# New instruction orders, engine shares and PSUM bank homes for a two-layer cross-attention kernel, with blank matmuls at three places instead of six

**Profiler page.** The page is one execution under the profiler, slowest core; times in us unless marked ns, Lnnn a source line. Parts: engine busy times, 40 slices in busy tenths (PEclk is TensorE's granted clock), DMA queues, the critical chain, the costliest instruction groups (busy, mean ns, idle before and its releaser), DMA issues.

```text
span 130.3 us, 3015 instructions; the slowest of 8 cores (128.6 to 130.3 us)
## 1 busy us (share of the span) xinstructions
PE 121.3 (93%) x1163; PEld 103.8 (80%) x1163; DVE 89.2 (68%) x192; ACT 66.3 (51%) x130; POOL 65.9 (51%) x68
## 2 busy tenths in 40 slices
PE   5879999999989999999989789999999988989992
PEld 2258889998759978999958669999988878779981
DVE  0648998996489999798999976440001169899471
ACT  4039969977493486679515263520270120863620
POOL 7672899998939609599892604100000000688100
PEclk9999998888899999999999999999999999999999
DMA  2999887996000000000000000000000000000013
GB/s 95 190 307 248 203 248 199 286 314 273 13 0 0 5 0 0 3 5 0 0 5 0 5 0 0 0 0 5 0 0 0 0 3 5 0 0 5 15 35 111
DMA packets 4333, 8.40 MB, mean 64 GB/s; under 512 B 736, under 2 KB 1888, under 8 KB 4064
## 3 DMA queue, kind: packets, MB, share of 16 engines
q1 hardware_dynamic: 4176, 8.06, 21.4%
q10 hardware_dynamic: 144, 0.15, 0.4%
HBM read 7.69 MB, written 0.52 MB: 63 GB/s over the span
## 4 chain that ended last, share of the span: by engine, by line
PE 73%; DVE 14%; issue 4%; DMA 3%; ACT 2%; POOL 1%; SPq 0%; DVEq 0%
PE banks L437 22%; PE banks L453 13%; PE banks L467 11%; PE banks L483 9%; PE banks L506 6%; PE banks L493 5%; PE banks L407 4%; DVE rmax L849 3%; DMA tok_even<-in_x 3%; PE banks L519 2%; DVE prob L853 2%; DVE k_B L805 1%; DVE o L862 1%; DVE stats L913 1%; ACT q L615 1%
## 5 line engine op out<-in xcount | busy, mean ns | idle before, releaser
L1064 POOL TENSOR_TENSOR prob<-prob,rmax 128x512 f32<-128x512 f32 x15 | 16.8, 1128 | 30.7 <-DVE rmax L849 30.3
L650 ACT ACTIVATE prob<-banks 128x512 f32<-128x512 f32 x24 | 13.3, 598 | 9.1 <-PE banks L493 8.8
L849 DVE TENSOR_REDUCE rmax<-prob 128x8 f32<-128x512 f32 x24 | 15.9, 677 | 1.2 <-POOL prob L1058 1.2
L467 PE MATMUL banks<-w_M,prob 128*128 128x256 f32 x64 | 14.5, 379 | 0.0
L493 PE MATMUL banks<-consts,prob 128*128 128x128 f32 x96 | 13.9, 282 | 0.2 <-POOL prob L1064 0.2
L467 PEld LDWEIGHTS banks<-w_M,prob 128*128 128x128 f32 x64 | 11.9, 190 | 1.5
L667 ACT ACTIVATE prob<-banks,consts 128x256 f32<-128x256 f32 x16 | 6.5, 476 | 12.0 <-PE banks L437 12.0
L493 PEld LDWEIGHTS banks<-consts,prob 128*128 128x128 f32 x96 | 10.9, 143 | 1.7 <-DVE prob L853 0.5
L881 DVE TENSOR_TENSOR tok_odd<-banks,x_and_bias 128x256 f32<-128x256 f32 x4 | 1.7, 425 | 14.9 <-PE banks L467 14.9
L1058 POOL TENSOR_TENSOR prob<-prob,maskB_off 128x512 f32<-128x512 f32 x7 | 10.0, 1461 | 1.9 <-DVE prob L840 1.9
L527 PE MATMUL banks<-blank 128*128 128x512 bf16 x27 | 8.7, 463 | 1.3 <-POOL half L1009 1.3
(11 more groups left out here) (153 smaller groups left out, 290.5 us busy)
## 6 DMA issues: line engine op xcount, KB each, us to landing
w_M<-in_w_M SPq DMA_DIRECT2D x2, 1024.0 KB, 15.3
ctx_feat<-in_ctx_features SPq DMA_DIRECT2D x2, 256.0 KB, 8.0
w_B_kv<-in_w_B_kv SPq DMA_DIRECT2D x1, 512.0 KB, 8.0
z_ctx<-in_ctx SPq DMA_DIRECT2D x2, 256.0 KB, 11.9
out<-tok_even SPq DMA_DIRECT2D x4, 128.0 KB, 1.7
brow<-in_rows SPq DMA_DIRECT2D x1, 384.0 KB, 10.5
tok_even<-in_x SPq DMA_DIRECT2D x2, 128.0 KB, 3.5
w_A_q<-in_w_A_q SPq DMA_DIRECT2D x1, 256.0 KB, 5.4
```

The costliest lines, as they stand in the source:

```text
L467: last = nc.tensor.matmul(b[:, 0:H], g[u][:, m, k, t * P:(t + 1) * P], raw["M_2"][:, 2 * m + k, :], start=(m == 0 and k == 0), stop=(m == ...
L650: nc.scalar.activation(prob[u][:, r, :, :].rearrange("p n k -> p (n k)"), b, ACT.Exp).then_inc(exped[u][r], 1)
L849: nc.vector.tensor_reduce(rmax[u][:, r, :], by_row(u, r), AX.X, ALU.max).then_inc(piece_step[u][r], 1)
L1064: nc.gpsimd.tensor_tensor(p3, p3, rmax[u][:, r, :].unsqueeze(2).broadcast_to([P, BL * TILE, S]), ALU.subtract).then_inc(piece_step[u][r], 1)
```

**Old kernel.**

- time before: 132.39 us (132.19 to 132.43)
- the profiled execution's own time: 132.11 us
- its span, slowest core: 130.3 us (the cores 128.6 to 130.3)
- TensorE busy: 121.3 us, 93%
- VectorE busy: 89.2 us, 68%
- ScalarE busy: 66.3 us, 51%
- GpSimd busy: 65.9 us, 51%
- TensorE's part of the chain that ended last: 73%
- VectorE's part of it: 14%
- DMA: 8.40 MB, nearly all in the first 33 us

**Computes.**

```python
# A: self-attention on x
q, k, v = split(layernorm(x, ln1) @ w_qkv + b_qkv)
x = x + attention(q, k, v, ltor_mask) @ w_ao + b_ao
# B: cross-attention to the context
q = layernorm(x, ln2) @ w_q + b_q
k, v = split(ctx @ w_kv + b_kv)
x = x + attention(q, k, v, cross_mask) @ w_co + b_co
# M: MLP
x = x + gelu(layernorm(x, ln3) @ w1 + b1) @ w2 + b2
# C: second layer, cross-attention to the normalised context, gated
a = layernorm(ctx, gamma, beta)
out = attention(x @ Wq.T, a @ Wk.T, a @ Wv.T, boolean mask)
x = x + tanh(gate) * (out @ Wo.T)

def attention(q, k, v, mask):      # A and B
    s = (q @ k.T) / sqrt(16)
    s = s * mask - 10000 * (1 - mask)
    return softmax(s) @ v
```

**Change tried.** All four order tables and the bank table are replaced; no function changes. Steps keep their work, but some change engine. Subtractions of the row maximum on VectorE: nine before (A 0.0, 3.0, 1.1, 3.1; B 3.0, 2.0, 0.0, 2.1, 3.1), five after (A 1.1; B 2.0, 2.1, 0.1; C 1.1), the rest on GpSimd. Offset additions on VectorE: three before, five after. Evictions of keys and queries on VectorE: A.K0.0, A.Q0.0, B.K0.0, B.K0.1, C.Q1.0 before, A.Q1.0 and A.Q0.0 after, the rest on ScalarE. The low parts of the weights C_q and C_o go from GpSimd to VectorE, M.zTlo.0 the other way; M.zThi.1 goes to ScalarE, C.xT.0 and C.oT0.1 change to VectorE and C.xT.1 to ScalarE. On TensorE C.K0.0 moves from A's end to B's end, and the queries of C come between the last steps of the MLP. The blanks ahead of A.oT.0, B.oT.0 and C.S1.1 are dropped, those ahead of A.zT.0, A.Q1.0 and B.AO.1 stay. The third and fourth output store swap. The diff has the names only:

```diff
--- before.py
+++ after.py
@@ -38,66 +38,66 @@
 
 ORDERS = {engine: [(step[:-2], int(step[-1])) for step in steps.split()] for engine, steps in {
     "pe": """
-        A.zT.0 A.Q1.0 A.K0.0 A.K1.0 A.Q0.0 A.V.0 A.zT.1 A.S0.0 A.S1.0 B.K1.0 A.Q1.1 A.Q0.1 A.K0.1 B.K1.1 A.K1.1
-        B.V.1 B.V.0 A.S1.1 A.T2.0 A.T0.0 B.K0.1 A.T3.0 B.K0.0 A.T1.0 A.S0.1 A.V.1 A.O1.0 C.cT.0 A.O0.0 A.oT.0 A.T2.1
-        A.AO.0 A.T1.1 A.T3.1 A.T0.1 C.K0.0 A.O1.1 A.O0.1 C.K1.0 A.oT.1 C.cT.1 B.zT.0 A.AO.1 B.Q1.0 B.Q0.0 C.K1.1
-        C.K0.1 B.S1.0 B.S0.0 B.zT.1 C.V.1 B.Q0.1 B.Q1.1 C.V.0 B.T3.0 B.S0.1 B.S1.1 B.T2.0 B.T1.0 B.T0.0 B.O1.0
-        B.O0.0 B.oT.0 B.T1.1 B.T2.1 B.AO.0 B.T0.1 B.T3.1 B.O0.1 B.O1.1 M.zT.0 B.oT.1 B.AO.1 M.H0.0 M.H1.0 M.H2.0
-        M.zT.1 M.Y0.0 M.H3.0 M.H2.1 M.Y1.0 M.H0.1 M.H3.1 M.H1.1 M.Y0.1 M.Y2.0 M.Y1.1 M.Y3.0 M.Y2.1 C.xT.0 M.Y3.1
-        C.Q0.0 C.Q1.0 C.xT.1 C.S0.0 C.S1.0 C.Q1.1 C.Q0.1 C.S1.1 C.S0.1 C.T1.0 C.T2.0 C.T3.0 C.T0.0 C.O1.0 C.T3.1
-        C.O0.0 C.oT1.0 C.T1.1 C.T0.1 C.oT0.0 C.AO1.0 C.T2.1 C.O0.1 C.O1.1 C.oT0.1 C.AO0.0 C.oT1.1 C.AO0.1 C.AO1.1
+        A.zT.0 A.Q1.0 A.K0.0 A.K1.0 A.Q0.0 A.zT.1 A.V.0 A.S0.0 A.S1.0 B.V.0 A.Q1.1 A.K0.1 A.K1.1 A.Q0.1 A.V.1 B.K1.0
+        A.T3.0 A.S0.1 B.K0.0 A.S1.1 A.T2.0 A.T1.0 A.T0.0 A.O1.0 A.O0.0 B.K1.1 B.V.1 A.oT.0 A.T0.1 B.K0.1 A.T3.1
+        A.T1.1 A.AO.0 A.T2.1 C.cT.0 A.O0.1 A.O1.1 C.cT.1 A.oT.1 C.K1.0 B.zT.0 A.AO.1 B.Q0.0 B.Q1.0 C.K0.1 C.K1.1
+        B.S0.0 B.S1.0 B.zT.1 C.V.1 B.Q0.1 B.Q1.1 C.V.0 B.T1.0 B.S1.1 B.S0.1 B.T0.0 B.T2.0 B.T3.0 B.O0.0 B.O1.0
+        C.K0.0 B.oT.0 B.T2.1 B.AO.0 B.T3.1 B.T0.1 B.T1.1 B.O1.1 B.O0.1 M.zT.0 B.oT.1 B.AO.1 M.H2.0 M.H3.0 M.H0.0
+        M.zT.1 M.H1.0 M.Y0.0 M.H1.1 M.Y1.0 M.H0.1 M.H2.1 M.Y2.0 M.H3.1 M.Y3.0 M.Y0.1 C.xT.0 M.Y1.1 C.Q1.0 M.Y2.1
+        C.Q0.0 M.Y3.1 C.S1.0 C.xT.1 C.S0.0 C.Q0.1 C.Q1.1 C.T3.0 C.S1.1 C.T2.0 C.S0.1 C.T1.0 C.O1.0 C.T0.0 C.T3.1
+        C.O0.0 C.T2.1 C.oT1.0 C.T0.1 C.O1.1 C.T1.1 C.AO1.0 C.oT1.1 C.O0.1 C.oT0.0 C.AO1.1 C.oT0.1 C.AO0.0 C.AO0.1
     """,
     "act": """
-        G.tanh.0 A.zT.0 A.Q1.0 B.cThi.0 A.K1.0 W.B_kv.0 B.cThi.1 A.V.0 A.zT.1 B.K1.0 A.Q1.1 A.Q0.1 A.K0.1 W.C_k.0
-        A.K1.1 B.K1.1 B.V.1 B.V.0 A.T2.0 A.T0.0 W.M_1.0 W.C_q.0 A.T3.0 A.T1.0 W.C_v.0 A.V.1 C.cT.0 G.C_o.0 C.cThi.0
-        W.C_o.0 A.oT.0 A.T2.1 A.T1.1 A.T3.1 A.T0.1 C.K0.0 C.K1.0 A.oT.1 C.cT.1 B.zT.0 B.Q1.0 B.Q0.0 C.K1.1 C.K0.1
-        B.zT.1 C.V.1 B.Q0.1 B.Q1.1 C.V.0 B.T3.0 B.T2.0 B.T1.0 B.T0.0 B.oT.0 B.T1.1 B.T2.1 B.T0.1 B.T3.1 B.oT.1
-        M.H0.0 M.H1.0 M.H2.0 M.H3.0 M.H0.1 M.H1.1 M.H2.1 M.H3.1 C.xT.0 C.Q0.0 C.Q1.1 C.Q0.1 C.T1.0 C.T2.0 C.T3.0
-        C.T0.0 C.T3.1 C.oT1.0 C.T1.1 C.T0.1 C.oT0.0 C.T2.1 C.oT0.1 C.oT1.1
+        G.tanh.0 A.zT.0 A.K0.0 B.cThi.0 A.K1.0 W.B_kv.0 B.cThi.1 A.V.0 A.zT.1 B.V.0 A.Q1.1 A.K0.1 A.K1.1 W.C_v.0
+        W.C_k.0 A.Q0.1 B.K1.0 A.T3.0 A.V.1 B.K0.0 A.T2.0 A.T1.0 A.T0.0 W.C_q.0 W.M_1.0 G.C_o.0 B.K1.1 B.V.1 A.oT.0
+        A.T3.1 A.T0.1 B.K0.1 A.T1.1 A.T2.1 C.cT.0 C.cThi.0 W.C_o.0 C.cT.1 A.oT.1 C.K1.0 B.zT.0 B.Q0.0 B.Q1.0 C.K0.1
+        C.K1.1 B.zT.1 C.V.1 B.Q0.1 B.Q1.1 C.V.0 B.T1.0 B.T0.0 B.T2.0 B.T3.0 C.K0.0 B.oT.0 B.T2.1 B.T3.1 B.T0.1
+        B.T1.1 B.oT.1 M.H0.0 M.zThi.1 M.H1.0 M.H2.0 M.H3.0 M.H0.1 M.H1.1 M.H2.1 M.H3.1 C.Q1.0 C.Q0.0 C.xT.1 C.Q0.1
+        C.Q1.1 C.T3.0 C.T2.0 C.T1.0 C.T0.0 C.T3.1 C.T2.1 C.oT1.0 C.T0.1 C.T1.1 C.oT1.1 C.oT0.0
     """,
     "dve": """
-        A.ln.0 A.off.0 small.0 A.norm.0 A.ln.1 A.K0.0 A.norm.1 B.cTlo.0 A.Q0.0 W.B_kv1.0 C.ln.0 A.mask3.0 A.mask2.0
-        A.mask1.0 A.mask0.0 B.off.0 A.off0.0 A.max2.0 A.max1.0 A.max0.0 A.max3.0 A.sub0.0 A.sub3.0 A.mask3.1
-        A.mask2.1 A.off3.1 C.ln.1 C.norm.0 A.mask1.1 A.max2.1 A.mask0.1 A.O1.0 A.max1.1 A.O0.0 A.max0.1 A.max3.1
-        A.sub1.1 A.sub3.1 B.K0.0 A.AO.0 B.off.1 B.ln.0 B.K0.1 A.O1.1 A.O0.1 C.norm.1 B.norm.0 C.off.1 W.M_11.0
-        C.cThi.1 W.M_10.0 A.AO.1 C.off.0 B.ln.1 W.C_v0.0 B.norm.1 B.mask3.0 B.mask2.0 B.mask1.0 B.mask0.0 B.max3.0
-        B.sub3.0 B.max2.0 B.sub2.0 B.max1.0 B.max0.0 B.mask1.1 B.sub0.0 B.mask2.1 B.mask0.1 B.max1.1 B.O1.0 B.max2.1
-        B.O0.0 B.max0.1 B.sub2.1 B.mask3.1 B.off3.1 B.max3.1 B.sub3.1 B.AO.0 M.ln.0 B.O0.1 M.norm.0 B.O1.1 M.zT.0
-        M.zThi.0 M.zTlo.0 B.AO.1 M.ln.1 M.norm.1 M.zT.1 M.zThi.1 M.zTlo.1 M.Y3.0 C.xTlo.0 M.Y3.1 C.Q1.0 C.xT.1
-        C.xTlo.1 C.mask1.0 C.mask0.0 C.max1.0 C.mask2.0 C.mask3.0 C.max2.0 C.max3.0 C.mask3.1 C.max0.0 C.mask1.1
-        C.max3.1 C.mask0.1 C.max1.1 C.max0.1 C.mask2.1 C.O1.0 C.max2.1 C.O0.0 C.oT1lo.0 C.oT0lo.0 C.AO1.0 C.O0.1
-        C.O1.1 C.oT0lo.1 C.AO0.0 C.oT1lo.1 C.AO0.1 C.AO1.1
+        A.ln.0 A.off.0 small.0 A.norm.0 A.ln.1 A.Q1.0 A.norm.1 B.cTlo.0 A.Q0.0 W.B_kv0.0 C.ln.0 A.mask0.0 B.off.0
+        A.mask3.0 A.mask2.0 A.off2.0 A.mask1.0 A.off3.0 A.max3.0 B.off.1 A.max1.0 A.off0.0 A.max0.0 C.off.0 A.max2.0
+        C.ln.1 A.mask1.1 A.mask0.1 A.off0.1 A.mask3.1 C.off.1 A.max0.1 A.mask2.1 A.O1.0 A.O0.0 A.max3.1 A.max1.1
+        A.max2.1 A.sub1.1 W.M_10.0 C.norm.1 C.norm.0 A.AO.0 B.ln.0 A.O0.1 A.O1.1 B.norm.0 W.C_o0.0 W.M_11.0 C.cThi.1
+        W.C_q0.0 A.AO.1 B.ln.1 W.C_v0.0 B.norm.1 B.mask1.0 B.mask0.0 B.mask3.0 B.max1.0 B.mask2.0 B.max0.0 B.off2.0
+        B.max2.0 B.sub2.0 B.max3.0 B.mask2.1 B.mask0.1 B.mask1.1 B.mask3.1 B.max2.1 B.O0.0 B.O1.0 B.sub2.1 B.max3.1
+        B.max1.1 B.max0.1 B.sub0.1 B.AO.0 M.ln.0 B.O1.1 M.norm.0 B.O0.1 M.zT.0 M.zThi.0 B.AO.1 M.ln.1 M.norm.1
+        M.zT.1 M.zTlo.1 M.Y3.0 C.xT.0 C.xTlo.0 M.Y3.1 C.mask2.0 C.mask3.0 C.xTlo.1 C.max3.0 C.mask1.0 C.max2.0
+        C.mask0.0 C.max1.0 C.max0.0 C.mask3.1 C.max3.1 C.mask2.1 C.max2.1 C.mask0.1 C.max0.1 C.O1.0 C.mask1.1
+        C.max1.1 C.sub1.1 C.oT1lo.0 C.O1.1 C.O0.0 C.AO1.0 C.oT1lo.1 C.O0.1 C.oT0lo.0 C.oT0.1 C.oT0lo.1 C.AO0.0
+        C.AO1.1 C.AO0.1
     """,
     "pool": """
-        zero.B.0 zero.A.0 A.rstd.0 zero.B.1 zero.A.1 A.rstd.1 W.B_kv0.0 B.cTlo.1 A.res.1 A.res.0 A.off2.0 A.off1.0
-        A.off3.0 A.sub2.0 W.C_k0.0 A.sub1.0 C.rstd.0 A.off2.1 C.rstd.1 W.C_q0.0 A.off1.1 A.off0.1 A.sub2.1 C.cTlo.0
-        A.sub0.1 W.C_o0.0 B.res.0 B.rstd.0 C.cTlo.1 B.res.1 B.rstd.1 B.off3.0 B.off2.0 B.off1.0 B.off0.0 B.sub1.0
-        B.off1.1 B.off2.1 B.off0.1 B.sub1.1 B.sub0.1 M.res.0 M.rstd.0 M.res.1 M.rstd.1 C.sub1.0 C.sub2.0 C.sub3.0
-        C.sub0.0 C.sub3.1 C.sub1.1 C.sub0.1 C.sub2.1
+        zero.A.0 zero.B.0 A.rstd.0 zero.B.1 zero.A.1 A.rstd.1 W.B_kv1.0 B.cTlo.1 C.rstd.0 A.res.0 A.res.1 A.off1.0
+        A.sub3.0 A.sub1.0 W.C_k0.0 A.sub2.0 A.sub0.0 A.off1.1 A.off3.1 A.sub0.1 A.off2.1 A.sub3.1 C.rstd.1 A.sub2.1
+        B.res.0 B.rstd.0 C.cTlo.0 C.cTlo.1 B.res.1 B.rstd.1 B.off1.0 B.off0.0 B.sub1.0 B.off3.0 B.sub0.0 B.sub3.0
+        B.off2.1 B.off1.1 B.off3.1 B.off0.1 B.sub3.1 B.sub1.1 M.res.0 M.rstd.0 M.zTlo.0 M.res.1 M.rstd.1 C.sub3.0
+        C.sub2.0 C.sub1.0 C.sub0.0 C.sub3.1 C.sub2.1 C.sub0.1
     """,
 }.items()}
 
 
 HOMES = """
-    A.zT.0:0 A.Q1.0:1 A.K0.0:2 A.K1.0:3 A.Q0.0:4 A.V.0:5 A.zT.1:6 A.S0.0:70 A.S1.0:12 B.K1.0:3 A.Q1.1:4 A.Q0.1:5
-    A.K0.1:6 B.K1.1:2 A.K1.1:1 B.V.1:3 B.V.0:0 A.S1.1:47 A.T2.0:5 A.T0.0:6 B.K0.1:1 A.T3.0:2 B.K0.0:3 A.T1.0:0
-    A.S0.1:75 A.V.1:6 A.O1.0:4 C.cT.0:2 A.O0.0:0 A.oT.0:5 A.T2.1:7 A.AO.0:6 A.T1.1:4 A.T3.1:2 A.T0.1:0 C.K0.0:5
-    A.O1.1:7 A.O0.1:3 C.K1.0:4 A.oT.1:6 C.cT.1:2 B.zT.0:0 A.AO.1:5 B.Q1.0:1 B.Q0.0:7 C.K1.1:3 C.K0.1:4 B.S1.0:62
-    B.S0.0:05 B.zT.1:1 C.V.1:7 B.Q0.1:3 B.Q1.1:4 C.V.0:2 B.T3.0:6 B.S0.1:51 B.S1.1:07 B.T2.0:3 B.T1.0:4 B.T0.0:2
-    B.O1.0:6 B.O0.0:1 B.oT.0:3 B.T1.1:0 B.T2.1:4 B.AO.0:5 B.T0.1:2 B.T3.1:6 B.O0.1:1 B.O1.1:3 M.zT.0:7 B.oT.1:0
-    B.AO.1:4 M.H0.0:2 M.H1.0:5 M.H2.0:6 M.zT.1:1 M.Y0.0:37 M.H3.0:0 M.H2.1:4 M.H0.1:2 M.H3.1:5 M.H1.1:6
-    M.Y0.1:10 C.xT.0:2 C.Q0.0:6 C.Q1.0:4 C.xT.1:5 C.S0.0:37 C.S1.0:20 C.Q1.1:1 C.Q0.1:6 C.S1.1:45 C.S0.1:73
-    C.T1.0:1 C.T2.0:2 C.T3.0:6 C.T0.0:0 C.O1.0:5 C.T3.1:1 C.O0.0:3 C.oT1.0:2 C.T1.1:6 C.T0.1:7 C.oT0.0:0
-    C.AO1.0:4 C.T2.1:1 C.O0.1:5 C.O1.1:3 C.oT0.1:6 C.AO0.0:2 C.oT1.1:7 C.AO0.1:0 C.AO1.1:1
+    A.zT.0:0 A.Q1.0:1 A.K0.0:2 A.K1.0:3 A.Q0.0:4 A.zT.1:5 A.V.0:6 A.S0.0:70 A.S1.0:12 B.V.0:3 A.Q1.1:4 A.K0.1:6
+    A.K1.1:7 A.Q0.1:5 A.V.1:2 B.K1.0:1 A.T3.0:3 A.S0.1:04 B.K0.0:6 A.S1.1:75 A.T2.0:1 A.T1.0:3 A.T0.0:2 A.O1.0:4
+    A.O0.0:0 B.K1.1:6 B.V.1:1 A.oT.0:3 A.T0.1:5 B.K0.1:2 A.T3.1:7 A.T1.1:4 A.AO.0:0 A.T2.1:6 C.cT.0:1 A.O0.1:3
+    A.O1.1:7 C.cT.1:5 A.oT.1:2 C.K1.0:4 B.zT.0:0 A.AO.1:6 B.Q0.0:1 B.Q1.0:3 C.K0.1:7 C.K1.1:5 B.S0.0:24
+    B.S1.0:06 B.zT.1:1 C.V.1:3 B.Q0.1:7 B.Q1.1:5 C.V.0:4 B.T1.0:2 B.S1.1:61 B.S0.1:03 B.T0.0:7 B.T2.0:5 B.T3.0:4
+    B.O0.0:2 B.O1.0:6 C.K0.0:0 B.oT.0:7 B.T2.1:3 B.AO.0:5 B.T3.1:1 B.T0.1:4 B.T1.1:2 B.O1.1:6 B.O0.1:0 M.zT.0:7
+    B.oT.1:3 B.AO.1:5 M.H2.0:1 M.H3.0:4 M.H0.0:2 M.zT.1:6 M.H1.0:0 M.Y0.0:73 M.H1.1:5 M.H0.1:2 M.H2.1:6 M.H3.1:0
+    M.Y0.1:14 C.xT.0:2 C.Q1.0:5 C.Q0.0:6 C.S1.0:03 C.xT.1:7 C.S0.0:25 C.Q0.1:6 C.Q1.1:1 C.T3.0:4 C.S1.1:03
+    C.T2.0:7 C.S0.1:56 C.T1.0:1 C.O1.0:2 C.T0.0:4 C.T3.1:3 C.O0.0:7 C.T2.1:0 C.oT1.0:1 C.T0.1:5 C.O1.1:4
```

(5 more changed lines are left out.)

**Estimate beforehand.** TensorE's queue was taken as the bound, broken by short waits for VectorE, GpSimd and ScalarE. 132.4 us less 0.8 us of blanks and 1.0 us of waits gave 130.6 us, range 128.3 to 133.2 us.

**Outcome.** The kernel now needs 1.2% less time.

The kernel after the change takes 130.84 us (130.46 to 130.93, 4 runs), the kernel before 132.29 us beside it: ratio 0.9883, interval 0.9862 to 0.9905, 1.45 us less.

What follows compares the result with a forecast made beforehand.

Steps and rivals of the forecast that it cites:

- 0.8 us of dropped blanks: Blanks ahead of A's and B's first output transposes and C's last scores: a third of their 2.5 us gained.
- 1.0 us of shorter waits of TensorE: In attention A and B and around the last layer's queries: about 1.0 us of TensorE's waits for VectorE goes.
- VectorE's lighter share: VectorE: five subtractions instead of nine, three evictions fewer, two more offset additions; about 1.0 us less waiting on TensorE.
- The waits that I named: TensorE's short waits, where time could come from: 0.8 us before the normalised tokens' transposes, 0.7 us before the scores.
- The way to a slower kernel: Bare waits in A and B lower TensorE's clock for some 4 us each, about 2 us twice: 134.6 us; slower 0.21.

Runs made afterwards that it cites:

- the last experiment: Changed kernel with three subtractions and two key evictions of A back on VectorE, two offset additions and two weight splits on GpSimd: 146.69 us, ratio 1.006 to the kernel before.

**Why the prediction of the gain was right, and which terms of it were not.**

The prediction was 130.6 us, from 0.8 us of dropped blanks and 1.0 us of shorter waits of TensorE; the kernel takes 130.84 us, 1.45 us less than before. The size is right, the terms are not: that their sum came out near is luck.

**Main cause.** TensorE got real work for the time in which VectorE normalises the first output of attention A and ScalarE evicts its transposes. Before, 2.55 us passed there with 0.88 us of real work in them; after, 4.75 us with 4.63 us of it, so 1.55 us were gained at one place. Moving just those projections of B ahead of the values again, and the output projection to its old place, made the kernel 2.54 us slower (146.77 against 144.23 us). Of this 1.7 us is the order (cores at 0.83 of the clock and without a further fall: 143.5 against 141.8 us, the kernel before 143.6; on cores at full clock it is 1.1 us), the rest a clock that fell in the waits. The new tables up to the end of A with the old ones behind gave 1.3 and 1.4 us of the 1.74 us that the change gave on chips that hold part of their cores at 0.83; the reverse was 1.1 us slower than the kernel before, mostly in executions in which a core's clock fell.

**The blanks, counted as 0.8 us: failed.** Dropping all nine from the kernel before gained nothing (medians of cores at full clock 128.5 against 128.65 us), since the transposes wait for VectorE either way, 0.82 us bare in A; its time even rose by 0.9 us, from 145.83 to 146.70 us. I had read rightly that they fill waits, and that the new order puts other steps there, but booked the gain to the blanks. It is that of the work put in their place, and larger. Put back into the changed kernel they cost nothing on cores at full clock and 1.5 us on cores at 0.83, because there they no longer stand in a wait.

**VectorE's lighter share, counted as 1.0 us in A, B and C: mis-sized and partly wrong.** Its busy time fell by 1.0 us only, 89.2 to 88.2 (medians of the cores). I left out two weight splits that came to it (1.4 us), and the records of the layer-norm steps are 1.8 us longer in all. Only A got shorter: on cores at like clock A is 2.54 us shorter (0.72 us of it a key projection moved to B), B 0.34 us longer with that projection in it, the MLP and C together 0.22 us longer. The waits that I named stayed: 0.8 us for the normalised tokens, and 0.44 us bare before C's last scores. Some shift of work is still needed with the new order. With three subtractions and two key evictions back on VectorE the kernel was 1.97 us slower than the change; with two offset additions and two weight splits on GpSimd for them, it was 0.6% slower than the kernel before, but there TensorE waited longest for GpSimd (2.0 us), so it doesn't single out VectorE. The new share with TensorE's order undone at that one place gained nothing. How much each is worth with the other placed at its best wasn't tried.

**The way to a slower kernel, the clock falling in bare waits: real, but not in this change.** In the changed kernel real work stands where two of the three groups of blanks were; on none of the 16 traced cores did the clock fall to its lower level before the last matmul. With the blanks dropped from the kernel before and nothing put in their place it did: after a bare wait of 1.10 us one of eight traced cores stood at 0.50, 1.2 GHz, for 3.4 us, and that stage took 1.07 us longer. By the mean clocks this happened in five of nine executions (146.70 to 146.97 us, the others 145.56 to 145.84), and on cores held at 0.83 in none of 39 with the blanks. So the mechanism that I named is there, at about half the 2 us that I gave each fall, and it is what the blanks guarded against.

**Not reckoned with:** the first scores of A come 0.5 us later on the cores compared (14.32 against 13.82 us), 0.3 us by the medians of all eight cores, which differ by 0.7 us and more among themselves. Stage by stage these cores give -2.54 + 0.34 + 0.22 + 0.50, about the 1.4 us between their spans (128.6 and 127.2 us). And the gain depends on the clock: on the later chips it was 1.8 us on cores at 0.83 and 0.65 us on cores at full clock.

**What to carry to other kernels.**

A blank matmul that ends in a wait marks a place where real work would be free: look for work of a later stage whose inputs are long there, and put it there, rather than drop the blank. Dropped alone, nine blanks gained nothing and in five of nine executions cost 1.1 us of fallen clock. List the starts of TensorE's steps and subtract the real work between two of them; a list of waits hides such a place, as blanks count as busy. When TensorE's queue becomes denser, look at once at what feeds it: the new order with two other ways of sharing A's work was 1.97 us slower than the change and 0.6% slower than the kernel before. And where cores run at different clocks, look at each core's mean clock before reading a difference of 1 us.

**What the runs showed of the hardware.**

TensorE's granted clock took a value between its two levels. On the cores read it stood at 0.81 of 2.4 GHz, above the 1.2 GHz level, for a while in A, from about 21 us, after TensorE had been busy without a break from 10 us on; core 4 of before left it at 28 us, core 3 of before at 36 us, in the same execution of the same kernel, and the dies' median spans differ there by 1.4 us (130.1 and 128.7 us). The windows of core 3 of before:

```profile
22.00:24.00 2.00, 2.00 (x17) 2.00 (x17) 1.89 (x4) 2.00 (x5) 2.00 (x3) 0.81 1.01 276
34.00:36.00 2.00, 2.00 (x46) 1.75 (x45) 1.07 (x3) 1.35 (x3) 1.69 (x2) 0.81 0.00 0
36.00:38.00 2.00, 1.94 (x31) 1.28 (x29) 1.47 (x5) 2.00 (x5) 0.20 (x1) 1.00 0.00 0
```

On the chips of the experiments pairs of cores stayed at 0.83 on the mean and their neighbours on the same die at full clock, as in the execution of the change there:

```profile
core 1: 141.7 us, clock 0.829
core 2: 128.6 us, clock 0.998
core 3: 126.7 us, clock 1.000
```

The Trainium skill ("TensorE: Matmul & The Clock Gate", Part 1, "Seeing it yourself") states a peak-current limit that takes a whole die to 13/16 of the clock once a third core of it runs dense matmuls, and holds it while the load lasts. The level agrees with the 0.81 of the windows. The extent doesn't: here two cores of a die were at it and two were not, and in the first executions it ended after 7 to 15 us with TensorE as busy as before; the measurement decides.

The clock also fell to its lower level, 0.50 or 1.2 GHz, in the middle of dense work, for 3.4 us each time. On a core at full clock this followed the values' matmuls of 34 columns and a bare wait of 1.10 us; on a core at 0.81 the same kind of matmuls and waits of 0.83 and 0.45 us. It didn't follow every such wait: with the nine blanks dropped three of four cores at full clock had the wait and kept 1.00. A fall cost 0.9 to 1.3 us of the stage in which it came (1.07 us in B at full clock, 35.95 and 36.37 us against 35.0 to 35.1 us in A at 0.81).

The clock also decides which engine bounds a stage. In the last experiment, where TensorE waits for GpSimd and VectorE, A took 35.8 us on cores at full clock and 36.25 us at 0.83. The same nine blanks cost 1.5 us at 0.83 and nothing at full clock, and VectorE's old share cost 2.2 us at 0.83 and 4.0 us at full clock (three subtractions and two key evictions, with the change's other steps kept): with a slower TensorE, VectorE has time to spare.
